# The relative-attention stacks of a two-layer transformer kernel: six loads one at a time, queries split and stored ahead of the keys

## The diff under test

The loads of the second layer's stacks have a function of their own, in which each transfer waits for the one ahead to land; the query stacks come first, the key stacks last. GpSimd splits the queries as soon as they are there and then the keys; SyncE stores the 18 query parts and then the 6 key parts, which have a semaphore of their own. The first layer is as it was.

```diff
+        s_scrk = sem("rel_key_parts_stored")
-        SCR = {"win": 16 * 12, "mla": 16 * 12, "rel": 16 * 24}
+        SCR = {"win": 16 * 12, "mla": 16 * 12, "rel": 16 * 18}
+        SCRK = 16 * 6
...
             def load_stacks(e, a, par):
                 sp.wait_ge(s_scr[a], e * SCR[a] + SCR[a])
-                if a == "rel":
-                    for n, name in enumerate(("qe", "qo")):
-                        sp.dma_start(q_stack[par][64 * n:64 * n + 6 * DH], scr[a, name]).then_inc(s_stk[a], 16)
-                        heads = slice(n * HT, n * HT + HT)
-                        sp.dma_start(k_pair[par][64 * n:64 * n + 6 * DH], scr[a, "k"][:, heads]).then_inc(s_stk[a], 16)
-                        sp.dma_start(q_pair[par][64 * n:64 * n + 6 * DH, heads], scr[a, "q"][:, heads])\
-                          .then_inc(s_stk[a], 16)
...
+            def store_rel_parts(e):
+                sp.wait_ge(s_parts["rel"], e * 2 + 1)
+                for s in range(6):
+                    p = Q_TERMS[s]
+                    for n, src in (("qe", q_parts[:, p * T:p * T + T]),
+                                   ("qo", q_parts[:, 3 * T + p * T:3 * T + p * T + T]), ("q", q_plain[:, p, :])):
+                        sp.dma_start(scr["rel", n][DH * s:DH * s + DH].rearrange("d h t -> h d t"), src)\
+                          .then_inc(s_scr["rel"], 16)
+                sp.wait_ge(s_parts["rel"], e * 2 + 2)
+                for s in range(6):
+                    sp.dma_start(scr["rel", "k"][DH * s:DH * s + DH].rearrange("d h t -> h d t"),
+                                 k_parts[:, K_TERMS[s], :]).then_inc(s_scrk, 16)
+
+            def load_rel_stacks(e, par):
+
+                sp.wait_ge(s_scr["rel"], e * SCR["rel"] + SCR["rel"])
+                begun = e * STK["rel"]
+                for n, name in enumerate(("qe", "qo")):
+                    heads = slice(n * HT, n * HT + HT)
+                    sp.dma_start(q_stack[par][64 * n:64 * n + 6 * DH], scr["rel", name]).then_inc(s_stk["rel"], 16)
+                    sp.wait_ge(s_stk["rel"], begun + 32 * n + 16)
+                    sp.dma_start(q_pair[par][64 * n:64 * n + 6 * DH, heads], scr["rel", "q"][:, heads])\
+                      .then_inc(s_stk["rel"], 16)
+                    sp.wait_ge(s_stk["rel"], begun + 32 * n + 32)
+                sp.wait_ge(s_scrk, e * SCRK + SCRK)
+                for n in range(2):
+                    heads = slice(n * HT, n * HT + HT)
+                    sp.dma_start(k_pair[par][64 * n:64 * n + 6 * DH], scr["rel", "k"][:, heads]).then_inc(s_stk["rel"], 16)
+                    sp.wait_ge(s_stk["rel"], begun + 80 + 16 * n)
...
             def prep(e, par):
-                store_parts(e, "rel")
-                load_stacks(e, "rel", par)
+                store_rel_parts(e)
+                load_rel_stacks(e, par)
                 store_meta(e, 1)
...
             def split_parts(e, a):
+                if a == "rel":
+                    pool.wait_ge(s_qkf[a], e * 2 + 1)
...
+                    last.then_inc(s_parts[a], 1)
+                    pool.wait_ge(s_qkf[a], e * 2 + 2)
+                    if prev[0] == "rel":
+                        pool.wait_ge(s_scrk, e * SCRK)
...
```

More of the change, by code:

```diff
@@ L424, in store_parts @@
                     parts = [("q", q_plain[:, p, :]), ("k", k_parts[:, K_TERMS[s], :])]
-                    if a == "rel":
-                        parts += [("qe", q_parts[:, p * T:p * T + T]),
-                                  ("qo", q_parts[:, 3 * T + p * T:3 * T + p * T + T])]
                     for n, src in parts:
@@ L433, in load_stacks @@
                 sp.wait_ge(s_scr[a], e * SCR[a] + SCR[a])
-                if a == "rel":
-                    for n, name in enumerate(("qe", "qo")):
-                        sp.dma_start(q_stack[par][64 * n:64 * n + 6 * DH], scr[a, name]).then_inc(s_stk[a], 16)
-                        heads = slice(n * HT, n * HT + HT)
-                        sp.dma_start(k_pair[par][64 * n:64 * n + 6 * DH], scr[a, "k"][:, heads]).then_inc(s_stk[a], 16)
-                        sp.dma_start(q_pair[par][64 * n:64 * n + 6 * DH, heads], scr[a, "q"][:, heads])\
-                          .then_inc(s_stk[a], 16)
[L441 to L445, removed]
+                sp.dma_start(q_stack[par][SHIFT:SHIFT + 2].rearrange("p h t -> p (h t)"), zrow_d)\
+                  .then_inc(s_stk[a], 16)
@@ new lines, in load_stacks @@
+                sp.dma_start(q_stack[par][0:6 * DH], scr[a, "q"]).then_inc(s_stk[a], 16)
+                sp.dma_start(k_stack[par][0:6 * DH], scr[a, "k"]).then_inc(s_stk[a], 16)
+            def store_rel_parts(e):
[10 more added lines that the diff above has]
+                                 k_parts[:, K_TERMS[s], :]).then_inc(s_scrk, 16)
@@ L614, in split_parts @@
             def split_parts(e, a):
-                links = {"mla": e * 4, "win": e * 4 + 2, "rel": e * 3 + 4 * B}[a]
+                links = {"mla": e * 4, "win": e * 4 + 2, "rel": e * 5 + 4 * B}[a]
                 prev = job_before(a, e)
@@ L618, in split_parts @@
                     pool.wait_ge(s_scr[prev[0]], prev[1] * SCR[prev[0]])
+                if a == "rel":
+                    pool.wait_ge(s_qkf[a], e * 2 + 1)
+                    g.tensor_tensor(q_plain[:, 0], q_f[:], one[:].to_broadcast([P, T]), ALU.mult).then_inc(s_linkp, 1)
+                    pool.wait_ge(s_linkp, links + 1)
+                    g.tensor_tensor(q_plain[:, 1], q_f[:], q_plain[:, 0], ALU.subtract)
+                    g.tensor_tensor(q_f[:], q_f[:], q_plain[:, 0], ALU.subtract).then_inc(s_linkp, 1)
+                    pool.wait_ge(s_linkp, links + 2)
+                    g.tensor_tensor(q_plain[:, 2], q_f[:], q_plain[:, 1], ALU.subtract).then_inc(s_linkp, 1)
+                    pool.wait_ge(s_linkp, links + 3)
+                    halves = q_parts[:].rearrange("p (n x) -> p n x", n=2)
+                    for p in range(3):
+                        last = g.tensor_tensor(halves[:, :, p * T:p * T + T - 1:2],
+                                               q_plain[:, p].rearrange("p (u n) -> p n u", n=2),
+                                               one[:].to_broadcast([P, T]).rearrange("p (n u) -> p n u", n=2), ALU.mult)
+                    last.then_inc(s_parts[a], 1)
+                    pool.wait_ge(s_qkf[a], e * 2 + 2)
+                    if prev[0] == "rel":
+                        pool.wait_ge(s_scrk, e * SCRK)
+                    g.tensor_tensor(k_parts[:, 0], k_f[:], one[:].to_broadcast([P, T]), ALU.mult).then_inc(s_linkp, 1)
+                    pool.wait_ge(s_linkp, links + 4)
+                    g.tensor_tensor(k_parts[:, 1], k_f[:], k_parts[:, 0], ALU.subtract)
+                    g.tensor_tensor(k_f[:], k_f[:], k_parts[:, 0], ALU.subtract).then_inc(s_linkp, 1)
+                    pool.wait_ge(s_linkp, links + 5)
+                    g.tensor_tensor(k_parts[:, 2], k_f[:], k_parts[:, 1], ALU.subtract).then_inc(s_parts[a], 1)
+                    return
                 pool.wait_ge(s_qkf[a], e * 2 + 2)
@@ L627, in split_parts @@
                 pool.wait_ge(s_linkp, links + 2)
[L628 to L640, removed]
+                g.tensor_tensor(q_plain[:, 2], q_f[:], q_plain[:, 1], ALU.subtract).then_inc(s_parts[a], 1)
+                g.tensor_tensor(k_parts[:, 2], k_f[:], k_parts[:, 1], ALU.subtract).then_inc(s_parts[a], 1)
             def tick(n):
```

## What the kernel has to compute

```python
def _L1_attn_ref(x, Wq, bq, Wk, bk, Wv, bv, Wo, bo, rel_emb):
    q, k, v = (split_heads(lin(x, W, b)) for W, b in ((Wq, bq), (Wk, bk), (Wv, bv)))
    idx = r[None, :] - r[:, None] + (MAX_LEN - 1)
    rel = rel_emb[idx]
    qk = jnp.einsum('bhld,bhrd->bhlr', q, k) / np.sqrt(HEAD_DIM)
    qk = qk + jnp.einsum('bhld,lrd->bhlr', q, rel)
    att = jax.nn.softmax(qk, axis=-1)
    out = jnp.einsum('bhlr,bhrd->bhld', att, v)
    return lin(out.transpose(0, 2, 1, 3).reshape(B, L, D_MODEL), Wo, bo)

x = L0_attn_x
xn = _layernorm(x)
x = x + _L0_attn_ref(xn, ...) + _L0_ffn_ref(xn, ...)
xn = _layernorm(x)
x = x + _L1_attn_ref(xn, ...) + _L1_ffn_ref(xn, ...)
```

## The kernel as it stood

| | before |
|---|---|
| median of 3 runs | 4666.42 us (4653.1 to 4667.39) |
| the profiled execution, its time | 4679.76 us |
| its span | 4677.9 us |
| TensorE matmuls busy | 3614.5 us, 77% |
| VectorE busy | 2543.1 us, 54% |
| ScalarE busy | 1410.0 us, 30% |
| GpSimd busy | 1298.8 us, 28% |
| chain that ended last: TensorE, VectorE, ScalarE, issue | 58%, 17%, 8%, 7% |
| in the second layer, 2297 to 2312 us: granted clock, DMA share | 1.00, 0.61 |
| 2312 to 2325 us | 0.85, 1.02 |
| 2325 to 2345 us | 0.67, 0.39 |

### One profiled run, no edit

How to read it: one execution, slowest core, us unless ns; L and a number is a source line. 1 busy time by engine, 2 the same in 40 slices (tenths; PEclk the granted TensorE clock), 3 DMA queues, 4 the chain that set the end, 5 groups by cost and what they waited for, 6 DMA issues and landing times.

```text
span 4677.9 us, 143068 instructions
## 1 busy us (share of the span) xinstructions
PE 3614.5 (77%) x64161; PEld 2914.8 (62%) x64161; DVE 2543.1 (54%) x6070; ACT 1410.0 (30%) x2485; POOL 1298.8 (28%) x1400
## 2 busy tenths in 40 slices
PE   3777777777777777838898888888888888799950
PEld 2555555555555555627788877778778887676630
DVE  6555655655655554126566666666666666643322
ACT  1333333333333323302233332233233333233310
POOL 3323222333233213331222222222122222102247
PEclk9999999989999998969999999999999999899975
DMA  3343333333333323543322233333332223314433
GB/s 76 72 81 70 68 65 65 68 67 73 77 74 72 80 41 90 165 91 61 67 58 57 52 62 71 70 71 64 64 69 58 54 57 60 74 37 129 129 104 99
DMA packets 240643, 346.59 MB, mean 74 GB/s; under 512 B 51832, under 2 KB 201304, under 8 KB 232288
## 3 DMA queue, kind: packets, MB, share of 16 engines
q1 hardware_dynamic: 202464, 250.64, 26.3%
q0 software_dynamic: 31424, 85.75, 6.1%
q10 hardware_dynamic: 6144, 1.06, 0.1%
HBM read 185.35 MB, written 150.91 MB: 72 GB/s over the span
## 4 chain that ended last, share of the span: by engine, by line
PE 58%; DVE 17%; ACT 8%; issue 7%; DMA 4%; POOL 4%; SPq 1%; ACTq 1%; POOLq 0%; DVEq 0%
PE ps L1909 10%; PE ps L1905 9%; PE ps L1943 5%; DVE negmax L1183 5%; PE ps L1933 4%; PE ps L1846 3%; DVE negmax L1231 3%; ACT probs L934 3%; ACT probs L836 3%; POOL probs L778 3%; PE ps L1666 2%; PE ps L2036 2%; PE ps L2037 2%; PE ps L1648 2%; PE ps L1605 2%
## 5 line engine op out<-in xcount | busy, mean ns | idle before, releaser
L1409 DVE TENSOR_REDUCE mcol<-ps 128x256 f32<-128x1024 f32 x512 | 626.8, 1224 | 516.2 <-PE ps L1909 510.6
L934 ACT ACTIVATE probs<-ps 128x512 f32<-128x512 f32 x1024 | 555.8, 595 | 1099.6 <-PE ps L1933 1091.9
L1909 PE MATMUL ps<-q_stack,rel_stack 128*128 128x32 bf16 x16384 | 829.2, 193 | 54.4 <-issue 54.4
L1909 PEld LDWEIGHTS ps<-q_stack,rel_stack 128*128 128x128 bf16 x16384 | 629.0, 101 | 55.3 <-issue 55.3
L1183 DVE TENSOR_REDUCE negmax<-ps 128x1 f32<-128x384 f32 (+6 forms) x528 | 408.6, 799 | 167.7 <-PE ps L1607 164.3
L1905 PE MATMUL ps<-k_stack,probs 128*128 128x32 bf16 x8192 | 370.2, 178 | 103.5 <-DMA k_stack<-scr_rel_q 40.3
L1905 PEld LDWEIGHTS ps<-k_stack,probs 128*128 128x128 bf16 x8192 | 309.4, 97 | 165.2 <-issue 88.9
L1905 PE MATMUL ps<-k_stack,o_raw_win 128*128 128x32 bf16 x8192 | 369.5, 178 | 54.0 <-ACT probs L934 28.1
L836 ACT ACTIVATE probs<-ps 128x512 f32<-128x512 f32 (+2 forms) x512 | 339.0, 702 | 223.1 <-PE ps L1650 220.6
L1905 PEld LDWEIGHTS ps<-k_stack,o_raw_win 128*128 128x128 bf16 x8192 | 308.2, 97 | 116.4 <-ACT probs L934 70.4
L1933 PE MATMUL ps<-crow,sel_c 128*128 128x128 bf16 x4096 | 330.5, 226 | 53.0 <-DVE crow L1423 51.0
(11 more groups left out here) (307 smaller groups left out, 7052.8 us busy)
## 6 DMA issues: line engine op xcount, KB each, us to landing
yd<-probs SPq DMA_DIRECT2D x78, 256.0 KB, 2.2
scr_mla_q<-q_plain SPq DMA_DIRECT2D x96, 128.0 KB, 2.4
scr_mla_k<-k_parts SPq DMA_DIRECT2D x96, 128.0 KB, 2.4
q_stack<-scr_mla_q SPq DMA_DIRECT2D x16, 768.0 KB
k_stack<-scr_mla_k SPq DMA_DIRECT2D x16, 768.0 KB
scr_win_q<-q_plain SPq DMA_DIRECT2D x96, 128.0 KB, 2.4
scr_win_k<-k_parts SPq DMA_DIRECT2D x96, 128.0 KB, 2.4
q_stack<-scr_win_q SPq DMA_DIRECT2D x16, 768.0 KB
```

Source lines behind the costliest of these rows:

```text
L934: nc.scalar.activation(pr[:, 2 * n:2 * n + 2, :, l:l + LB], PS[:, b + n, :].rearrange("p (k h l) -> p k h l", k=2, h=H), ACT.Exp).then_inc ...
L1409: v.tensor_reduce(mcol[:, t % 2], src, AX.X, ALU.max).then_inc(s_rm, 1)
L1909: last = mm(out[:, :, 2 * u:2 * u + 2], rel_stack[:, c:c + P], qe[:, :, l0 + 2 * u:l0 + 2 * u + 2], start=False, stop=True, skip_group_che ...
```

## A guess before measuring

TensorE was taken to pace the second layer, waiting largely for issue; 4666 - 127 (stalls) - 15 (clock) + 2 (first sequence) = 4526 us, stated as 4535 us, 8 times in 10 between 4485 and 4610.

## Timing with the edit

Change in run time: -3.1%.

| | before | after |
|---|---|---|
| median of 4 runs | 4666.91 us (4653.1 to 4676.93) | 4526.12 us (4507.02 to 4528.81) |
| ratio | | 0.9687, 95% interval 0.9669 to 0.9706 |
| the profiled execution, its span | 4677.9 us | 4505.2 us |

The kernel is 141 us faster by the medians. The two profiled executions lie 173 us apart: the one of after took 19 us less than its median, the one of before 13 us more than its own. Why runs differ by 20 us no trace here shows.

A forecast was written before the change was run, and what follows sets the result against it.

The forecast's parts named there:

- The saved stalls: TensorE's issue waits in the second layer: about 8.5 of 10.6 us lost per sequence would go, 127 us over 15 sequences.
- The clock: Granted clock of 0.67 for 20 us behind the gap in TensorE's work: some 1 us gained per sequence, 15 us.
- A fetch waits behind at most one transfer: Second-layer instruction fetches would queue behind at most one 768 KB load, 8.4 us, not behind some 22 us.
- What the serial loads add, 12 us a sequence, is hidden: Six landings in a row, perhaps 12 us longer per sequence, hidden because SyncE stands 29 us right behind the loads.
- The queries' earlier stores are hidden too: The queries' earlier stores in the second layer were taken as hidden by SyncE's 29 us waits, with no cost.
- The first sequence: Only it waits for its stacks: queries start some 7 us sooner, serial loads give it back, about 2 us lost.
- The sum: 4666 - 127 - 15 + 2 = 4526 us, stated as 4535 since some fetches still wait behind a 768 KB transfer.

## Review

### Why the prediction was right in its time and wrong in what hides the cost

**The main cause.** TensorE ran out of instructions in the second layer. In each of 15 sequences six loads of the next sequence's stacks, 3 MB, were issued together; they kept the DMA engines 94 to 98% busy for 22 us, in which one to three packets of instructions were fetched, and TensorE stood once for 6.7 to 9.3 us and once for 1.1 to 5.2 us. Each of these 30 waits ended 2.5 to 3.8 us after a packet of instructions had been moved, the long ones all while the loads were still in flight. With one load in flight at a time six or seven packets came in 34 us. TensorE's waits for issue fell from 166.8 to 27.4 us, which is 139 us of the 162 us that the attention of the 16 sequences became shorter in the traces. The medians moved by 141 us, from 4666.91 to 4526.12 us; 4535 us had been forecast, in a range of 4485 to 4610 us.

The Trainium skill, "Runtime: NRT & Kernel Launch", Instruction fetch mechanics, says that the sequencer fetches the next 16 KiB of instructions through a DMA queue of its own while it executes the current ones. The trace agrees: the instruction queue moved 8.29 MB in 506 packets, 16.4 KB each.

**The saved stalls** were put at 127 us: 8.5 of 10.6 us in each of 15 sequences, read from TensorE's waits for issue behind the loads, and laid to instruction fetches that queue behind stack data. They measured 139.4 us. This mechanism was right and the size 9% low, since only 1.8 us a sequence stayed where 2.1 us had been allowed, and one more line of 7.8 us had waited.

**The clock** was put at 15 us. In the traces 162.4 - 139.4 = 23 us are left, and TensorE's busy time for the same 47,346 matmuls fell by as much, from 1787.62 to 1764.49 us (its waits for ScalarE and VectorE moved by 3 us in all). In the sequence read most closely the granted clock during and behind the loads was 0.85 and 0.67 before, so for part of the time at 1.2 GHz, and 1.00 after, 2.4 GHz. So the term was 20 to 23 us. That the profiled executions are further apart than the medians (173 against 141 us) leaves this term uncertain by more than its error.

**A fetch waits behind at most one transfer**, by the bytes queued ahead of it: right in direction, wrong as a rule. With the changed kernel's loads sent two at a time, at most 1152 KB in flight, 95.9 us of waits were left and it took 4617.81 us. But when the kernel before sent its six transfers, same sources and bytes and still together, to DRAM from the third sequence on (the stacks then keep their old contents), it took 4522.9 us, as fast as the change: they were through in 12.5 us at 256 GB/s, at a share of 0.71, and two or three fetches passed in that time. So the number of bytes issued at once doesn't set the stall. In one sequence each, the loads into SBUF kept the engines full for 22 us, the first fetch behind them came 12.0 us after they were issued, and the stall was 8.50 us; behind the copies, in the sequence with their longest stall, it came after 8.0 us, and the stall was 3.80 us. A fetch that waits for the data ahead of it, priced by the time which that data takes and not by its bytes, would fit both. Whether that time or the writing into SBUF itself holds the fetch up, no run here separates.

The Trainium skill, "DMA: Bandwidth & Descriptors", Queues, rings and completion order, says that each engine takes turns between its queues packet by packet. The packets of the loads were 11 KB each (3.09 MB in 281 large ones, 17.6 on each engine in 22 us, one per 1.25 us), so by that rule a fetch would wait about 1.25 us, an estimate. The trace shows no packet of instructions for 12.0 us after the first load was issued; here the measurement decides.

**What the serial loads add, 12 us a sequence, is hidden:** this is the step that failed. The length was right, 34 us for 22 us, but the slack was read from the wrong wait. SyncE stood 29 us behind the loads for the gate data, and that was taken for slack; the deadline of the stacks is the next sequence's first tile, and it comes sooner once the stalls are gone. The trace of before had the numbers: that tile came 34 to 41 us after the first load was issued, so 23 to 30 us without 11 us of stalls, and the serial loads take 33 us. With the loads serial and nothing else changed the kernel took 4627.09 us: TensorE waited 6.0 us on average in each of 15 sequences for the last key load, 89.8 us, which nearly fills the 101 us to the change. With the loads still serial and the key loads cut to one row from the third sequence on, that wait was all but gone and the kernel took 4549.67 us. In the changed kernel the last load lands 0.3 to 4.6 us ahead of the first matmul that reads it.

**The queries' earlier stores are hidden too:** put at nothing, and wrong for the same reason. They start the loads sooner in each sequence: in one of them 2282.14 - 2200.2 = 82 us after its first tile, where it was 2309.97 - 2217.2 = 93 us. With the new order and the loads together again the kernel took 4631.6 us, 37 us less than before; on top of the serial loads the order is worth 101 us. That the time came out is luck in this step: the change brought both halves, and the forecast did not see that it needs both.

**The first sequence** was put at 2 us lost. It starts 5.6 us sooner (2085.2 for 2090.8 us): the first load begins 14.9 us earlier (2051.91 for 2066.84 us), where 7 us had been allowed, and the serial loads give back 9.4 us (33.2 us for 23.8 us to the last landing).

**The sum.** The forecast had 127 + 15 - 2 = 140 us, and the medians moved by 141 us. In the traces the same three terms measured 139 + 23 + 6 = 168 us, between two executions that lie further apart than the medians. So a forecast sum of 4526 us beside a median of 4526.12 us is in part luck.

### What to carry to other kernels

Look for waits for issue that come at the same place of every iteration and see whether bulk loads are in flight there; the instruction queue's packets in that window say whether TensorE is starved. Spreading the loads cured it here, but makes them longer, and each stall removed also brings the deadline nearer: measure the slack to the first reader in a timeline without the stalls, and start the loads earlier by as much. Change both at once or the gain moves into a wait for data, as it did here: with the loads alone spread out, 90 us of waits for data took the place of 132 us of waits for issue.

### What the runs showed of the hardware that was not expected

- Six transfers together of the same DRAM sources took 22 us at 141 GB/s into SBUF, with a DMA share of 0.98, and 12.5 us at 256 GB/s into DRAM, with 0.71. Behind the first TensorE waited about 8 us for instructions, behind the second at most 3.80 us.
- TensorE went on 2.5 to 3.8 us after a late packet of instructions, in 30 waits of one execution.
- One 768 KB load alone took 8.2 us from issue to landing and a 384 KB load 4.4 us, so six one after the other needed 34 us where six together needed 22 us.
- Two loads in flight instead of one brought back half of the waits for issue (95.9 us for 27.4 us, 166.8 us with six), though at most 1152 of 3072 KB were in flight.
